# Experts of a mixture layer: every token through every expert, or tokens grouped by their chosen experts

## The chip, the core and the metric

The kernel runs on one core of a Trainium2 chip. The core has TensorE (PE, matrix products, with a separate record PEld for the loading of its stationary operand), VectorE (DVE), ScalarE (ACT), GpSimd (POOL), and SyncE (SP), which here only issues transfers. The metric is the device time of one execution in microseconds (us), median over runs.

## What is computed

Two transformer layers on `x` of 4 batches x 512 tokens x 256 features, all float32.

```python
x = x + attention0(layernorm(x))        # 16 heads of 128, window of 128
x = x + ffn0(layernorm(x))
x = x + attention1(layernorm(x))        # 16 heads of 16, batches of 512
x = x + ffn1(layernorm(x))              # ternary weights

def ffn0(x):                            # 2048 tokens, H=256, I=176, E=16, TOP_K=6
    shared_out = silu_and_mul(xf @ shared_w1.T) @ shared_w2.T     # 352 features
    probs = softmax(xf @ gate_w.T)
    routing_weights, selected = top_k(probs, 6)
    combine = zeros((T, E)).at[arange(T)[:, None], selected].add(routing_weights)
    gate_up = einsum('th,eoh->teo', xf, w1)
    act = silu_and_mul(gate_up)
    moe_out = einsum('te,tei,ehi->th', combine, act, w2)
    return moe_out + shared_out
```

The reference puts every token through all 16 experts and weighs ten of them with zero.

## The kernel before

The whole program is one stream of instructions for each engine, written out by hand, with a semaphore wait before each dependent step. Four stages follow each other: attention 0, the experts (ffn0), attention 1, and the ternary layer (ffn1). A float32 product is made of three float32r products of high and low parts (`split_product`, lines 1449 to 1451); ScalarE makes a high part by a copy, VectorE the low part by a subtraction.

**Experts, before.** The 16 experts' and the shared features (16 x 176 + 352 = 3168) are laid side by side and cut into 25 tiles of 128 features. For each of 4 batches and each tile, `expert_step` on TensorE does 12 matmuls that move 512 tokens (gate and up halves, two parts of 128 inputs, three products each, L1449 to L1451, `w1moe`) and 12 that move 256 output features (`w2moe`). ScalarE takes silu (L1298), VectorE multiplies by the up half (L941) and by the row of routing weights of that feature's expert (L951, `c_rows`), ScalarE and VectorE split the result (L1281, L955). `route` on VectorE computes the softmax and the best six of 16 (L900 to L917); a weight of zero stands for an expert that was not chosen. The routing weights go to memory and come back spread over partitions by transfers of SP (`spread_rows`). The layer norm of the next batch is done by `norm_stats` and `norm_apply` on VectorE in the middle of a batch. POOL only raises to the power -1/2 (L498). `first_heads` puts the turning, projections and splits of attention 1's first batch between the last batch's tiles.

**Attention 1, before.** `pair_step(b, n, ...)` handles pair n (0 to 7) of heads of batch b in 8 places i: a score matmul (L1722) whose maximum VectorE takes (L1027), a second score matmul (L1735) whose exponential ScalarE takes (L1370), and the products with the values (L1761). Work for the next batch is placed between: `norm_stats` of the next batch at n = 1; POOL's `norm_apply` (L598) and `add_bias` (L578); the turning of the normed tiles by `turn_chunk` at (n, i) = (3, 6) and (4, 0) (L1667); the low parts by POOL (`low_part`, L605) from `raw`; `project_tile(b + 1, 0, ...)` at (4, 5) and (5, 3), which waits for `raw_used`. The heads' rows go to memory and back, stacked, by SP (`keep_copies`, `stack_pair`).

The order inside POOL's loop over batches b of attention 1 is: low parts of the second tile of projections, `rstd`, `norm_apply`, `add_bias`, a weight transfer, `low_part` of the two chunks, low parts of the next batch's first tile, and the additions to `x_res` for the batch before.

Of the kernel before, what the change touches and what calls it, by code (L numbers as in the profile page):

```python
# [42 lines left out]
FEATS = EXPERTS * INTER + SHARED  # L43
FT = -(-FEATS // P)
ROUTE, ROUTED = 18, 17
SHARED_TILES = SHARED // P
WEIGHTED = FT - SHARED_TILES
C_RING = 3
SG_RING = 3
PIECE = 32  # L50
# [29 lines left out]
def build(nc, dram, out):  # L80
    with ExitStack() as ctx:
# [7 lines left out]
        copies, comb_rows = dram["copies"], dram["comb_rows"]  # L89
# [3 lines left out]
        xn = sb("xn", [P, TT, D])  # L93
# [46 lines left out]
        w1moe = [sb(f"w1moe_{part}", [P, FT, KT, 2, P], F32R, part_b) for part in ("hi", "lo")]  # L140
        w2moe = [sb(f"w2moe_{part}", [P, FT, D], F32R, part_b) for part in ("hi", "lo")]
        gate = sb("gate", [P, KT, 2, EXPERTS], F32R, part_b)
        w2_in = sb("w2_in", [P, 2, D], where=part_b)
        w1_in = yT[:].rearrange("p s (c h f) -> p s c h f", c=KT, h=2)
        c_rows = sb("c_rows", [P, C_RING, SEQ], where=part_b)
        sb("gap_b0", [P, 64], where=part_b)
        lg = sb("lg", [P, TT, EXPERTS], where=part_b)
        gmax = sb("gmax", [P, TT], where=part_b)
        gate_in = lg[:, 0:KT, :]
# [4 lines left out]
        gmark = sb("gmark", [P, TT, EXPERTS + 2], where=part_b)  # L154
        gexp = gmark[:, :, 0:EXPERTS]
        gmask = lg
        comb = sb("comb", [P, TT, PIECE], where=part_b)

        cT = xn[0:PIECE, 0:2, :].rearrange("p a d -> p (a d)")
        sb("gap_b1", [P, 256], where=part_b)  # L160
        sg = sb("sg", [P, SG_RING, SEQ], where=part_b)
        moe_act = [sb(f"moe_act_{part}", [P, 2, SEQ], F32R, part_b) for part in ("hi", "lo")]
        part_b.close()
# [54 lines left out]
        comb_kept = sem("comb_kept")  # L218
        c_loaded = [sem(f"c_loaded{i}") for i in range(C_RING)]
        moe_loaded = [sem(f"moe_loaded{i}") for i in range(2)]  # L220
        moe_high, moe_split = sem("moe_high"), sem("moe_split")
# [30 lines left out]
        comb_turned, comb_step = sem("comb_turned"), sem("comb_step")  # L252
        gate_exp = sem("gate_exp")
        gu_ready, silu_ready, gated_ready = sem("gu_ready"), sem("silu_ready"), sem("gated_ready")
        weighted = sem("weighted")
        act_high, act_ready, y_used = sem("act_high"), sem("act_ready"), sem("y_used")
# [38 lines left out]
        weighted_tile = lambda j: -1 if j == 0 else j - 2 if j >= 2 else None  # L295
        summed_tile = lambda j: j - 2 if j < 2 else j - 3 if j >= 3 else None
        sg_slot = lambda j: 1 if j % FT == FT - 1 else j % FT % SG_RING

        def slot_age(j):

            age = 1
            while sg_slot(j - age) != sg_slot(j):
                age += 1
            return age


        def owners(m):

            owner = [EXPERTS if f < SHARED else min((f - SHARED) // INTER, EXPERTS - 1) for f in range(m * P, m * P + P)]
            starts = [f for f in range(P) if f == 0 or owner[f] != owner[f - 1]]  # L310
            return [(owner[f], f, end) for f, end in zip(starts, starts[1:] + [P])]

        c_slot = lambda m: (m - SHARED_TILES) % C_RING

        def c_count(m):

            return 16 * sum(len(owners(i)) for i in range(SHARED_TILES, m + 1) if c_slot(i) == c_slot(m))

        C_COUNTS = [max(c_count(m) for m in range(SHARED_TILES, FT) if c_slot(m) == s) for s in range(C_RING)]

        def c_last(b, m):

            before = [i for i in range(SHARED_TILES, FT) if c_slot(i) == c_slot(m)]
            at = before.index(m)
            return b * WEIGHTED + before[at - 1] - SHARED_TILES + 1 if at else (b - 1) * WEIGHTED + before[-1] - SHARED_TILES + 1

# [31 lines left out]
        def _(sp):  # L358
# [34 lines left out]
            wait(sp, out0_added, BATCHES * TT)  # L393
            sp.dma_start(gate_in, dram["gate"]).then_inc(gate_loaded, 16)

            def keep_comb(b):

                sp.wait_ge(route_step, b * ROUTE + (3 + ROUTE))
                sp.dma_start(comb_rows[b], cT[0:EXPERTS + 1, :]).then_inc(comb_kept, 16)
                sp.wait_ge(comb_kept, 16 * (b + 1))  # L400

            def spread_rows(b, m):

                if b >= 1 or m >= SHARED_TILES + C_RING:
                    sp.wait_ge(weighted, c_last(b, m))
                for row, first, end in owners(m):
                    sp.dma_start(c_rows[first:end, c_slot(m), :],
                                 comb_rows[b, row].unsqueeze(0).to_broadcast((end - first, SEQ))
                                 ).then_inc(c_loaded[c_slot(m)], 16)
# [28 lines left out]
            for j in range(FT + 4):  # L438
                if j < FT:
                    if j >= 2:  # L440
                        sp.wait_ge(moe_split, j - 1)
                    sp.dma_start(w1_in[:, j % 2], dram["w1moe"][:, j]).then_inc(moe_loaded[j % 2], 16)
                    sp.dma_start(w2_in[:, j % 2, :], dram["w2moe"][:, j]).then_inc(moe_loaded[j % 2], 16)
                if j == SHARED_TILES + 4:
                    keep_comb(0)
                if j >= SHARED_TILES + 4:
                    spread_rows(0, j - 4)
            for b in range(1, BATCHES):
                keep_comb(b)
                for m in range(SHARED_TILES, FT):  # L450
                    if b == BATCHES - 1 and m == 12:
                        sp.wait_ge(gu_ready, b * FT + 11)
                        sp.dma_start(wqk1_in[:], dram["wqk1"]).then_inc(wqk1_loaded, 16)
                        sp.dma_start(wv1_in[:], dram["wv1"]).then_inc(wv1_loaded, 16)
                        sp.dma_start(wo1[:], dram["wo1"]).then_inc(c_rest_loaded, 16)
                        sp.dma_start(bo1[:], dram["bo1"].unsqueeze(0).to_broadcast((P, D))).then_inc(c_rest_loaded, 16)
                    spread_rows(b, m)
                    if b == BATCHES - 1:
                        if m == 21:
                            sp.wait_ge(rows_kept, 2 * 16)  # L460
                            keep_copies(0, 0)
                        if m == 22:
                            stack_pair(0, 0)
                            stack_pair(0, 1)
                        if m == 23:
                            keep_copies(0, 1)

# [19 lines left out]
        def _(pool):  # L487
# [82 lines left out]

            pool.wait_ge(out0_added, BATCHES * TT)
            for i in range(1, BATCHES + 1):
                rstd(i)

            def add_bias(b):
# [5 lines left out]
            pool.wait_ge(gu_ready, (BATCHES - 1) * FT + 21)  # L581
            nc.gpsimd.memset(v1[:], 0.0).then_inc(c_consts_ready, 1)
            pool.wait_ge(c_consts_ready, 1)
            nc.gpsimd.memset(v1[:].rearrange("p t (h c) -> p t h c", h=HEADS1)[:, :, :, HD1:HD1 + 1], 1.0
                             ).then_inc(c_consts_ready, 1)
            pool.wait_ge(gu_ready, (BATCHES - 1) * FT + 23)
            nc.gpsimd.memset(nm1[:], 0.0).then_inc(c_consts_ready, 1)
            pool.wait_ge(y_added, BATCHES * TT)
            pool.wait_ge(c_rest_loaded, 2 * 16)
            pool.wait_ge(xn_ready, BATCHES * TT + TT)  # L590
            add_bias(0)

            def norm_apply(i, b):

                pool.wait_ge(xn_turned, i * KT + 1)
                pool.wait_ge(ln_rstd, i + 1)
                for t in range(TT):
                    nc.gpsimd.tensor_scalar(xn[:, t, :], x_res[:, b * TT + t, :], bn_mv[:, t, 0:1], ln_rs[:, t:t + 1],  # L598
                                            ALU.subtract, ALU.mult).then_inc(xn_ready, 1)
# [25 lines left out]

            for b in range(BATCHES):
# [6 lines left out]
                if b == 0:  # L633
                    pool.wait_ge(gu_ready, BATCHES * FT)
                if b + 1 < BATCHES:
                    pool.wait_ge(xn_ready, i * TT + TT)
                    add_bias(b + 1)
                    name, dst = (("wm1", wm1), ("wm2", wm2), ("b1m", b1m))[b]
                    pool.dma_start(dst[:], dram[name]).then_inc(wd_loaded, 16)
                for c in range(KT):  # L640
                    low_part(b, 2 + c, [x[:, c, :] for x in xnT], xnT_high, i * KT + c + 1)
# [1331 lines left out]
```

## Time and profile before

| what | value |
|---|---|
| median of 3 runs | 1400.46 us (1398.41 to 1400.88) |
| span of the profiled execution, first to last instruction | 1395.9 us |
| granted TensorE clock, mean over the span | 0.982 of 2.4 GHz |
| TensorE busy | 1338.7 us, 96% |
| VectorE busy | 1053.6 us, 75% |
| ScalarE busy | 728.6 us, 52% |
| GpSimd busy | 484.1 us, 35% |
| experts' stage, in the timeline | about 592 to 1044 us |

The profile gives no separate time for the profiled execution itself; its span is 4.6 us under the median of the runs. Busy time of TensorE counts overlapping, modelled ends, so the spacing of the starts of matmuls, not the mean duration of one, tells what a matmul costs.

### The profile page before, as it was taken

To read this page: it belongs to the slowest core of one execution; us is meant where nothing else is said; L and a number is where in the kernel's file an instruction comes from. 1 tells how busy PE (TensorE), PEld (TensorE's weight loads), DVE (VectorE), ACT (ScalarE), POOL (GpSimd) and SP (SyncE) were. 2 spreads that over 40 slices of the span, in tenths; PEclk is the share of its full clock that TensorE was granted. 3 is DMA by queue.
4 is the path that set the end of the run, shared out by engine and by line. 5 is a ranking of instruction groups with operands and counts; after the bars stand their busy time and mean duration, and the time that the engine had idled before them with its cause. 6 is when DMAs were issued, how large, how long until landed. Compare 5 with 4: busy or idle time off the path is not lost.

```text
span 1395.9 us, 24045 instructions
## 1 busy us (share of the span) xinstructions
PE 1338.7 (96%) x8050; PEld 1068.4 (77%) x8050; DVE 1053.6 (75%) x2479; ACT 728.6 (52%) x1899; POOL 484.1 (35%) x687
## 2 busy tenths in 40 slices
PE   4799999999999999899999999999999999999898
PEld 3688988998899889778888888888884444444477
DVE  6889999999999999667755455454647878788455
ACT  4775566556555655444432332232325676766655
POOL 5766656665666576300000000000003141324121
PEclk9999999999999999999999999999996999999999
DMA  5200000000000000055411212112152343332001
GB/s 182 81 39 1 2 1 1 1 2 1 1 1 1 1 2 1 1 159 156 144 40 61 68 40 62 66 41 95 61 181 76 118 144 121 118 120 65 0 19 43
DMA packets 45781, 80.98 MB, mean 58 GB/s; under 512 B 5496, under 2 KB 13816, under 8 KB 45372
## 3 DMA queue, kind: packets, MB, share of 16 engines
q1 hardware_dynamic: 45052, 77.25, 17.1%
q0 software_dynamic: 608, 2.20, 0.5%
q8 instruction: 66, 1.08, 0.3%
q14 instruction: 55, 0.45, 0.1%
HBM read 64.70 MB, written 15.87 MB: 58 GB/s over the span
## 4 chain that ended last, share of the span: by engine, by line
PE 67%; DVE 13%; POOL 5%; issue 4%; ACT 2%; DMA 0%; DVEq 0%; SPq 0%; ACTq 0%; POOLq 0%
PE ps L1449 13%; PE ps L1451 13%; PE ps L1450 13%; PE ps L1722 5%; PE ps L1761 4%; PE ps L1536 3%; PE ps L1492 3%; POOL rope L539 2%; PE ps L1857 2%; DVE ssum L827 2%; POOL rms L537 2%; PE ps L1880 2%; DVE qkn L816 2%; DVE nmax L807 1%; DVE nm L1027 1%
## 5 line engine op out<-in xcount | busy, mean ns | idle before, releaser
L1027 DVE TENSOR_REDUCE nm<-ps 128x1 f32<-128x512 f32 x256 | 166.3, 684 | 46.0 <-PE ps L1722 45.5
L1370 ACT ACTIVATE pT<-ps 128x512 f32<-128x512 f32 x256 | 143.1, 599 | 66.3 <-PE ps L1735 64.5
L498 POOL TENSOR_TENSOR ln_rs<-ln_ve,minus_half 128x4 f32<-128x4 f32 x12 | 15.0, 1252 | 434.4 <-DVE ln_ve L688 434.4
L1449 PE MATMUL ps<-xnT_lo,w1moe_hi 128*128 128x512 f32 x400 | 160.0, 400 | 0.2 <-DVE sg L941 0.2
L1450 PE MATMUL ps<-xnT_hi,w1moe_lo 128*128 128x512 f32 x400 | 158.7, 397 | 0.0
L1451 PE MATMUL ps<-xnT_hi,w1moe_hi 128*128 128x512 f32 x400 | 158.7, 397 | 0.0
L941 DVE TENSOR_TENSOR sg<-ps,sg 128x512 f32<-128x512 f32 x100 | 69.0, 690 | 112.0 <-ACT sg L1298 111.7
L1281 ACT ACTIVATE moe_act_hi<-sg 128x512 fp32r<-128x512 f32 x100 | 63.2, 632 | 151.9 <-DVE sg L951 147.9
L539 POOL TENSOR_TENSOR rope<-rope 128x384 f32<-128x384 f32 x128 | 132.7, 1037 | 0.0
L1449 PE MATMUL ps<-wqkv_lo,xnT_hi 128*128 128x512 f32 x256 | 126.2, 493 | 6.7 <-DVE wqkv_lo L740 2.9
L1298 ACT ACTIVATE sg<-ps 128x512 f32<-128x512 f32 x100 | 59.6, 596 | 124.5 <-PE ps L1451 124.5
L1536 PE MATMUL ps<-qkT 128*128 128x128 f32 x896 | 121.6, 276 | 0.0
L955 DVE TENSOR_TENSOR moe_act_lo<-sg,moe_act_hi 128x512 fp32r<-128x512 f32 x100 | 69.1, 691 | 64.4 <-ACT moe_act_hi L1281 64.4
L1735 PE MATMUL ps<-qsm,kst 64*128 64x512 f32 x256 | 110.7, 486 | 3.8 <-ACT pT L1370 3.5
L1449 PE MATMUL ps<-w2moe_lo,moe_act_hi 128*128 128x256 f32 x400 | 113.5, 284 | 0.6 <-DVE moe_act_lo L955 0.6
L537 POOL TENSOR_TENSOR rms<-msq,minus_half 128x3 f32<-128x3 f32 x128 | 110.4, 863 | 10.0
L1451 PE MATMUL ps<-w2moe_hi,moe_act_hi 128*128 128x256 f32 x400 | 112.3, 281 | 0.0
L1450 PE MATMUL ps<-w2moe_hi,moe_act_lo 128*128 128x256 f32 x400 | 112.0, 280 | 0.0
L1536 PEld LDWEIGHTS ps<-qkT 128*128 128x128 f32 x896 | 111.0, 193 | 0.6
L1722 PE MATMUL ps<-kst,qst 64*128 64x512 f32 x256 | 104.8, 482 | 3.8 <-DVE nm L1027 3.5
L1207 ACT ACTIVATE rope<-ps 128x384 f32<-128x384 f32 x128 | 62.7, 490 | 85.3 <-PE ps L1451 85.0
L1192 ACT ACTIVATE probT<-ps 128x256 f32<-128x256 f32 x128 | 49.2, 384 | 109.3 <-PE ps L1565 81.3
(204 smaller groups left out, 3772.5 us busy)
## 6 DMA issues: line engine op xcount, KB each, us to landing
c_rows<-comb_rows SPq DMA_DIRECT2D x36, 256.0 KB, 3.2
copies<-qk_hi SPq DMA_DIRECT2D x32, 256.0 KB
qst<-copies SPq DMA_DIRECT2D x32, 256.0 KB, 2.7
kst<-copies SPq DMA_DIRECT2D x32, 256.0 KB, 3.0
yT<-in_w1moe SPq DMA_DIRECT2D x25, 256.0 KB, 2.6
x_res<-in_wqkv SPq DMA_DIRECT2D x8, 512.0 KB, 4.6
copies<-qk_lo SPq DMA_DIRECT2D x16, 256.0 KB
c_rows<-comb_rows SPq DMA_DIRECT2D x16, 224.0 KB, 3.0
```

The lines of the kernel that those rows point to most:

```text
L537: nc.gpsimd.tensor_tensor(rms[:, s, :], msq[:, s, :], minus_half[:, 0:3], ALU.pow).then_inc(rms_ready, 1)
L539: nc.gpsimd.tensor_tensor(rope1[:, s, :], rope1[:, s, :], rope2[:, s, :], ALU.add).then_inc(rotated, 1)
L941: V.tensor_tensor(sg[:, s, :], ps[:, 2 + j % 2, :], sg[:, s, :], ALU.mult).then_inc(gated_ready, 1)
L955: V.tensor_tensor(moe_act[1][:, m % FT % 2, :], sg[:, s, :], moe_act[0][:, m % FT % 2, :], ALU.subtract).then_inc(act_ready, 1)
L1027: V.tensor_reduce(nm1[:, n % 2, t, col:col + 1], ps[:, 1 + s1_slot(p), :], AX.X, ALU.max, negate=True).then_inc(s1_max, 1)
L1370: A(pT1[:, u % 2, 2 * (m % 2) + h, c, :], ps[:, 4 + e % 2, :], ACT.Exp, scale=SCALE1).then_inc(p1_ready, 1)
L1449: MM(out, left[0], right[1], start=first, stop=False, skip_group_check=True)
L1450: MM(out, left[1], right[0], start=False, stop=False, skip_group_check=True)
L1451: return MM(out, left[0], right[0], start=False, stop=last, skip_group_check=True)
L1536: ins = MM(bank[:, h, part, :], qkT[:, m % K_RING, h, :], qkT[:, (m if part else m - GROUPS) % K_RING, 2, :], start=not alone(m) and h == ...
L1722: MM(ps[:, 1 + s1_slot(p), :], qst[rows, n % STACK_RING, t * P:(t + 1) * P], kst[rows, n % STACK_RING, :], start=True, stop=True).then_inc ...
L1735: MM(ps[:, 4 + e % 2, :], kst[rows, m % STACK_RING, c * P:(c + 1) * P], qsm[rows, m % 2, :], start=True, stop=True).then_inc(st_ready, 1)
```

## The change

The experts' stage is rewritten around tiles of 128 tokens. A "unit" is one tile of 128 token rows with one set of 176 features (gate, up and down weights of one expert, or one half of the shared 352).

- First come 32 shared units: 16 token tiles x 2 halves. Then come 126 places of one expert each. The tokens form two groups: batch 0 (39 places) and batches 1 to 3 (87 places). The number of places is fixed when the program is built, so that each expert's tokens, rounded up to tiles of 128, always fit. The matmuls run over all 126 whatever the routing.
- `route` computes the best six as before; `count_ranks` counts, by matmuls with a triangle of ones, the place of each token within its expert; `place_tokens` makes from it the row number of each (token, choice) and the expert that owns each place.
- POOL scatters rows (256 features and 16 routing weights, 1088 bytes) to `x_rows` in memory by 96 indirect transfers of 128 rows (24 for group 0, 72 for group 1). SP loads each place's tile of rows (`load_rows`) and stores its result (`store_y`). POOL gathers the results back into `x_res` with 96 indirect transfers that add (24 for each batch).
- For a unit TensorE does: `gate_up` (6 matmuls that move 352 columns of weights), `turn_act` (2 transposes), `turn_row` (2 transposes, for a new row tile), `down` (5 matmuls that move 256 columns). Tokens are now the stationary side. From place 0 on, the address of the weights comes from a register that TensorE's queue loads from `owner_i` (`find_owner`).
- Weights of all 18 sets are kept in SBUF as high and low parts, split by ScalarE, VectorE and, for four experts, POOL, during the last steps of attention 0 and the shared units. Before, at the start, they are copied from one place of memory to another (`w_raw`), and `x_rows` is filled with zeros, while attention 0 runs.
- The projections of attention 1's first batch (`first_heads`, `project_tile`, `project_values`), with the transfers behind them (`keep_copies(0, ...)`, `stack_pair(0, ...)`), now come after the last unit, and so do the two memsets of `v1` and `nm1` on POOL.
- In attention 1, POOL's gathers for batches 2 and 3 stand between the weight transfer and `low_part` of b = 0 and 1; for b = 0 the statistics, turning and projections ahead move from n = 1, (3, 6), (4, 0), (4, 5), (5, 3) to n = 4, (5, 2), (5, 6), (6, 3), (7, 1).

The diff, cut to its core:

```diff
+PLACES = tuple((TOP_K * n + EXPERTS * (P - 1)) // P for n in GROUP_TOKENS)   # 39, 87
+SHARED_UNITS = SHARES * NTILES                                            # 32
+UNITS = SHARED_UNITS + SLOTS                                              # 158
 # SP
+            sp.dma_start(w_raw, dram["wexp"]).then_inc(w_copied, 16)
+            def load_rows(i):
+                if i in FIRST_SLOT:
+                    sp.wait_ge(scattered[g], 16 * TOP_K * len(tiles_of(g)))
+                if i >= XG_RING:
+                    sp.wait_ge(row_turned, NTILES + i - XG_RING + 1)
+                    sp.wait_ge(w_picked, i - XG_RING + 1)
+                sp.dma_start(xg[:, i % XG_RING, :], x_rows[group_at(i)][rows_at(i), :])
 # POOL
+            def scatter(g):
+                pool.wait_ge(index_ready, g + 1)
+                for t in tiles_of(g):
+                    for e in range(TOP_K):
+                        nc.gpsimd.indirect_dma_start(out=x_rows[g][:, :], out_offset=..., in_=rows_in(t), in_offset=None)
+            def gather(tiles):
+                for e in range(TOP_K):
+                    for t in tiles:
+                        if t >= TT or e >= 1:
+                            pool.wait_ge(gathered[t % TT], 16 * (TOP_K * (t // TT) + e))
+                        nc.gpsimd.indirect_dma_start(out=x_res[:, t, :], ..., compute_op=ALU.add)
+            rstd(3)
+            rows_apply(3)
+            scatter(0)
+            scatter(1)
...
+            pool.wait_ge(y_used, UNITS)
+            nc.gpsimd.memset(v1[:], 0.0).then_inc(c_consts_ready, 1)
...
             for b in range(BATCHES):
                 rstd(i)
                 norm_apply(i, (b + 1) % BATCHES)
                 if b + 1 < BATCHES:
                     add_bias(b + 1)
                     pool.dma_start(dst[:], dram[name]).then_inc(wd_loaded, 16)
+                if b + 2 < BATCHES:
+                    gather(range((b + 2) * TT, (b + 3) * TT))
                 for c in range(KT):
                     low_part(b, 2 + c, ...)
 # TensorE
+            for k in range(UNITS + 2):
+                if k < UNITS:
+                    gate_up(k)
+                if SHARED_UNITS <= k + 1 < UNITS:
+                    find_owner(k + 1)          # nc.tensor.value_load(owner_i[0:1, i:i + 1], ...)
...
+                if 0 <= k - 1 < UNITS:
+                    turn_act(k - 1)
+                if q is not None:
+                    turn_row(q)
+                if 0 <= k - 2 < UNITS:
+                    down(k - 2)
 # VectorE, in step k
+                    pick_weight(q - NTILES)    # tensor_tensor_reduce, 16 elements
+                    gated(k)                   # two scalar_tensor_tensor, 176 and 48 elements
+                    split_act(k - 1)           # 256
+                    split_row(q)               # 256
 # ScalarE, in step k
+                    keep_y(place_of(k - 3))    # 256
+                    silu(k)                    # 176
+                    keep_act(k - 1)            # 256
+                    keep_row(q)                # 256
```

## Rows read from the trace of the kernel before

**Rows 1.** Page, part 1: busy time of each engine, share, instructions.

```profile
PE 1338.7 (96%) x8050; PEld 1068.4 (77%) x8050; DVE 1053.6 (75%) x2479; ACT 728.6 (52%) x1899; POOL 484.1 (35%) x687
```

**Rows 2.** Stretches of the span: length, busy of five engines, clock, DMA share, GB/s.

```profile
592.00:1043.00 451.00, 446.50 (x2549) 388.23 (x2549) 257.66 (x526) 161.27 (x278) 8.50 (x7) 0.99 0.29 91
...
1118.00:1180.00 62.00, 60.91 (x369) 29.79 (x369) 47.26 (x86) 43.82 (x82) 18.17 (x15) 1.00 0.37 126
```

**Rows 3.** Timeline of TensorE inside an expert step (start us, length us).

```profile
1000.76 0.60 PE L1692 MATMUL ps<-ident,xn 128*128 128x128 f32 x4
1001.12 0.48 PE L1449 MATMUL ps<-xnT_lo,w1moe_hi 128*128 128x512 f32 x1
1001.43 0.40 PE L1450 MATMUL ps<-xnT_hi,w1moe_lo 128*128 128x512 f32 x1
1001.67 0.39 PE L1451 MATMUL ps<-xnT_hi,w1moe_hi 128*128 128x512 f32 x1
...
1004.00 0.28 PE L1449 MATMUL ps<-w2moe_lo,moe_act_hi 128*128 128x256 f32 x1
1004.11 0.28 PE L1450 MATMUL ps<-w2moe_hi,moe_act_lo 128*128 128x256 f32 x1
...
1005.42 0.39 PE L1449 MATMUL ps<-xnT_lo,wqk_hi 128*128 128x512 f32 x1
```

**Rows 4.** Groups of instructions by shape (count, busy us, mean ns, idle before).

```profile
L941 DVE TENSOR_TENSOR sg<-ps,sg 128x512 f32<-128x512 f32 x100 | 69.0, 690 | 112.0 <-ACT sg L1298 111.7
L924 DVE TENSOR_TENSOR x_res<-ps,x_res 128x256 f32<-128x256 f32 x16 | 5.7, 416 | 0.1
L740 DVE TENSOR_TENSOR wqkv_lo<-x_res,wqkv_hi 128x1024 fp32r<-128x1024 f32 x8 | 10.4, 1305 | 1.3 <-ACT wqkv_hi L1173 1.3
L1086 DVE SCALAR_TENSOR_TENSOR wt<-wm,whalf,wneg 128x512 fp32r<-128x512 f32 x8 | 6.7, 836 | 0.0
L1298 ACT ACTIVATE sg<-ps 128x512 f32<-128x512 f32 x100 | 59.6, 596 | 124.5 <-PE ps L1451 124.5
L1166 ACT ACTIVATE xnT_hi<-ps 128x256 fp32r<-128x256 f32 x16 | 6.1, 384 | 7.9 <-PE ps L1468 7.9
```

**Rows 5.** Timeline of VectorE: first and last of one batch's routing, 23 instructions.

```profile
602.75 0.28 DVE L900 TENSOR_REDUCE lg<-ps 128x64 f32<-128x128 f32 x1
...
606.18 0.23 DVE L917 TENSOR_TENSOR comb<-lg,gprob 128x64 f32<-128x64 f32 x1
```

**Rows 6.** Timeline at the joint of the experts and attention 1.

```profile
1042.94 0.96 PE L1722 MATMUL ps<-kst,qst 64*128 64x512 f32 x3
...
1048.51 3.07 DVE L1027 TENSOR_REDUCE nm<-ps 128x1 f32<-128x512 f32 x5
...
1050.56 1.11 PE L1747 MATMUL ps<-ident,nm 128*128 128x128 f32 x4
```

**Rows 7.** Timeline of POOL in attention 1, batch b = 0.

```profile
1059.23 4.85 POOL L598 TENSOR_SCALAR xn<-x_res,bn_mv,ln_rs 128x256 f32<-128x256 f32 x4 [0.20 <-POOL ln_rs L498]
1064.22 2.37 POOL L578 TENSOR_TENSOR x_res<-x_res,bo 128x1024 f32<-128x1024 f32 x1
1066.53 0.67 POOL L639 DMA_DIRECT2D wm<-in_wm  x1
1073.44 1.28 POOL L605 TENSOR_TENSOR xnT_lo<-raw,xnT_hi 128x512 fp32r<-128x512 f32 x1 [6.24 <-ACT raw L1356]
1075.93 1.30 POOL L605 TENSOR_TENSOR xnT_lo<-raw,xnT_hi 128x512 fp32r<-128x512 f32 x1 [1.21 <-ACT raw L1356]
```

**Rows 8.** Timeline of TensorE, b = 0: turning, projection ahead, two pairs' turns.

```profile
1071.11 1.12 PE L1667 MATMUL ps<-ident,xn 128*128 128x128 f32 x4
...
1078.99 0.50 PE L1449 MATMUL ps<-xnT_lo,wqk_hi 128*128 128x512 f32 x1
...
1083.60 0.63 PE L1747 MATMUL ps<-ident,nm 128*128 128x128 f32 x4 [0.23 <-DVE otok L1056]
...
1090.73 0.66 PE L1747 MATMUL ps<-ident,nm 128*128 128x128 f32 x4
```

**Rows 9.** DMA issues: queue, count, KB each, median us from issue to landing.

```profile
qst<-copies SPq DMA_DIRECT2D x32, 256.0 KB, 2.7
kst<-copies SPq DMA_DIRECT2D x32, 256.0 KB, 3.0
b1m<-in_b1m POOLq DMA_DIRECT2D x1, 4.0 KB, 2.5
```

More of the change, by code:

```diff
@@ L293, in with_older @@
             return m // STEPS * OLDER_STEPS + max(m % STEPS - GROUPS + 1, 0)
[L295 to L325, printed above, removed]
+        def row_of(k):
+            return k // SHARES if k < SHARED_UNITS else NTILES + k - SHARED_UNITS
@@ new lines, in build @@
+        tiles_of = lambda g: range(0, TT) if g == 0 else range(TT, NTILES)
+        rows_in = lambda t: xn[:, t, :] if t < TT else late_rows[:, t - TT, :]
+        stores_of = lambda g, s: len([i for i in range(FIRST_SLOT[g] + PLACES[g]) if i % 2 == s])
+        LINKS_BEFORE = lambda b: 2 + LINKS * b
+        LN1_AT = UNITS - 30
+        NORM_AT = lambda b: 6 * (b - 1)
+        ROUTE_AT = lambda b: 2 * TT * b + 7
+        HIGH_AT = {0: 2, 1: 3, 2: 4, **{4 + 2 * n: 5 + n for n in range(EXPERTS - 5)}}
@@ L328, in s1_slot @@
+        LOW_BY_POOL = (5, 7, 9, 11)
+        LOW_BY_DVE = {k: e for k, e in HIGH_AT.items() if e >= 5 and e not in LOW_BY_POOL}
+        NEXT_AT = lambda b: 4 if b == 0 else 1
+        TURN_AT = lambda b: ((5, 2), (5, 6)) if b == 0 else ((3, 6), (4, 0))
+        AHEAD_AT = lambda b: ((6, 3), (7, 1)) if b == 0 else ((4, 5), (5, 3))
+        TURN1_AT = LN1_AT + 9
         def s1_slot(p):
@@ L436, in stack_pair @@
                                  ).then_inc(stacked[n % STACK_RING], 16)
[L438 to L466, printed above, removed]
+            sp.wait_ge(rows_kept, 2 * 16)
+            keep_copies(0, 0)
+            stack_pair(0, 0)
+            stack_pair(0, 1)
+            keep_copies(0, 1)
             for b in range(BATCHES):
@@ new lines, in _, with low_heads @@
+            for s in range(2):
+                pool.wait_ge(y_stored[s], 16 * stores_of(0, s))
+            gather(tiles_of(0))
+            def low_heads(count, w, w_in):
+                pool.wait_ge(wc_high, count)
+                nc.gpsimd.tensor_tensor(w[1][:].rearrange("p c f -> p (c f)"), w_in[:], w[0][:].rearrange("p c f -> p (c f)"),
+                                        ALU.subtract).then_inc(wc_split, 1)
+            low_heads(1, wqk1, wqk1_in)
+            low_heads(2, wv1, wv1_in)
@@ L1042, in pair_step @@
                                 dve.wait_ge(raw_used, raw_before(2))
+                            else:
+                                for t in range((b + 1) * TT, (b + 2) * TT):
+                                    dve.wait_ge(gathered[t % TT], 16 * TOP_K * (t // TT + 1))
                             dve.wait_ge(xn_ready, i_next * TT)
@@ L1353, in keep_raw @@
+            act.wait_ge(y_used, UNITS)
+            for n in range(4):
+                split_tile(0, n // 2, n % 2, 6 + n % 2, False)
+            act.wait_ge(c_consts_ready, 2)
+            for half in range(2):
+                keep_values(0, half, False, 6 + half)
             def keep_raw(b, off):
@@ new lines, in gate_up @@
+            def gate_up(k):
+                q, out = row_of(k), ps[:, 2 + k % 2, 0:GU]
+                pe.wait_ge(row_split, q + 1)
+                if k < SHARES:
+                    pe.wait_ge(w_split_d, k + 1)
+                if k == SHARED_UNITS:
+                    pe.wait_ge(w_split_d, SHARES + EXPERTS - len(LOW_BY_POOL))
+                    pe.wait_ge(w_split_p, 2 * len(LOW_BY_POOL))
+                if k >= 2:
+                    pe.wait_ge(gated_ready, k - 1)
+                for c in range(KT):
+                    x = [x[:, q % 2, c * P:(c + 1) * P] for x in xT]
+                    high, low = (weights_of(k, part * HIGH + c * GU, GU) for part in range(2))
+                    MM(out, x[0], low, start=c == 0, stop=False, skip_group_check=True)
+                    MM(out, x[1], high, start=False, stop=False, skip_group_check=True)
+                    ins = MM(out, x[0], high, start=False, stop=c == KT - 1, skip_group_check=True)
+                ins.then_inc(gu_ready, 1)
```

912 lines of the change are left out of this document (565 added, 347 removed).

## Prediction, made before the changed kernel was run

> **What bounds it now.** I read the busy shares first [rows 1], then the stretches [rows 2], then the timeline of one expert step [rows 3], then the groups by shape for prices [rows 4]. The reader is to see that TensorE is the bound nearly everywhere: 1338.7 us busy. The experts' stage takes 451 us, TensorE busy for 446.5 of them at clock 0.99, while VectorE has 258 and POOL 8.5 [rows 2]. So an expert step costs what its matmuls cost. Inside it one 512-column matmul follows another after 0.233 us (ten of them from 1001.67 to 1004.00), a 256-column one after 0.118 (twelve from 1004.00 to 1005.42), and a transpose after 0.09 (four from 1000.76 to 1001.12); the first matmul behind transposes takes 0.08 more (0.31) [rows 3]. 12 x 0.233 + 12 x 0.118 = 4.2 us, times 100 steps = 421 us: the stage, less its routing products, turns and first heads.
>
> **TensorE's work after.** A place costs 6 matmuls of 352 columns (352/512 x 0.233 = 0.16 each, 0.96), 5 of 256 (0.59), 4 transposes (0.36) and one step behind transposes (0.08): 2.0 us. 126 places: 252 us. Shared units have half as many row turns: about 1.85, 32 of them 59 us, and the routing products of 16 tiles as before, some 9 us. Together 320 us against 421 + 9: by matmuls alone 110 us are saved. What follows is what eats them.
>
> **Shared units: VectorE paces them.** Its prices from [rows 4]: 0.42 for 256 columns out of PSUM, 0.69 for 512, 1.31 for 1024, so 0.15 + 0.00105 per column; a neighbour hides about 0.05 of each. Per unit: `gated` 0.34 + 0.20, `split_act` 0.42, half a `split_row` and half an addition 0.42 together: 1.38, less overlap 1.2; 32 of them 38 us. Eleven weight splits of 960 and 256 columns: 1.5 each, 16.5. Four routings: 3.7 us each for the chain of 23 small operations [rows 5], with the rank copies 16. Statistics of three batches 6, placement of group 0 5. Sum 81 us in 32 units, over TensorE's 68. Single steps hold up to 4 us of it and others almost none, where TensorE sets the pace, so I take 95 (bounds: 68, TensorE alone, and 149, the two one after the other). The first unit can start at 596. ScalarE's and VectorE's splits inside the last ten attention steps cost 4 us (0 to 8). Shared units end at 695. Placement of group 1 (192 and 1392 elements wide) adds 8 on VectorE: 703.
>
> **A place's pace.** VectorE: pick 0.2, `gated` with a pointer scalar (0.84 against 0.69 at 512 columns [rows 4]) 0.75, two splits 0.84: 1.8, less overlap 1.6. ScalarE: three copies of 0.38 and a silu of 0.32 [rows 4]: 1.46. Both fit under 2.0, but the round `turn_row`, `keep_row`, `split_row`, next `turn_row` stands behind silu, `keep_act`, `gated` and `split_act`: it closes about 2.1 us after `gate_up` ends, where TensorE would want it at 2.2. Nothing is left over for the queue of TensorE, which loads a register and works out seven weight addresses per place. The trace of before has no register load and no such address. Bounds: nothing, if it runs ahead of the array, and, if it doesn't, one transfer's round trip: 2.5 us from issue to landing of 4 KB [rows 9], added to each place. The queue does run ahead by part of a unit, so I take 0.3, nearer the first: 2.3 us a place, 290 us. The Trainium skill (DMA: Bandwidth & Descriptors, section Latency and other measured facts) gives `tensor_load` a floor of about 0.6 us; added whole it would make an estimate of 2.6 us a place and a result 38 us later, hidden it would change nothing.
>
> **Indirect transfers.** The trace has none. The nearest row is a plain POOL transfer, 0.67 us on its queue [rows 7]; an indirect one also reads 128 indices and builds an address for each, so c = 1.05 us each, between 0.67 and 2.0 (three times the plain one). Group 0's 24 are issued behind `rows_apply(3)`, about unit 19, and end at 681: just in time. Group 1's 72 start at 711 and have landed at 711 + 75.6 + 3 = 790; TensorE wants the first such tile 37 places after 703, at 788: a wait of 2. The last `down` is then at 703 + 290 + 2 = 995.
>
> **The joint.** Before, projections and stacked rows of attention 1's first batch lay between expert tiles; now they follow: two projections 2.8, split 1.3, six transfers issued and landed 5, two stacked loads 4: 13 us until the first score matmul (9 to 18), at 1008. Before, this matmul was at 1042.9 but the pair crawled beside the last additions: its first turn was at 1050.6 [rows 6]. A clear pair needs 6.5 us for it (nine reductions of 0.61 and a matmul), so before counts as 1044. So far: 36 us gained.
>
> **What comes back in attention 1.** A gather is 6 rounds of 4 transfers, each waiting for the round before to land: 6 x max(4c, 3) = 25 us. It now stands on POOL between the weight transfer and `low_part` [rows 7], and behind `low_part` wait TensorE's projections ahead (`raw_used`). Before, 4.85 + 2.37 + 0.67 were enough and POOL then idled 6.24. b = 0: from normed tiles to low parts now 2.4 + 0.7 + 25 + 2.6 = 31; TensorE is at its projection 8.5 us after the turn (7.9 before [rows 8]): 22 us of wait. The norm itself, moved from n = 1 to n = 4 with its turn at (5, 2), has 8.5 us where statistics, power and norm need 12.5: 4 more. b = 1: the same 31, with 14 us of room from norm to (4, 5): 17. Sum 43 us, on the path, since TensorE is busy 60.9 of 62 us here [rows 2] and has nothing else in its queue. Batch 1's gather (25 us from the last unit) is needed only at n = 4, some 30 us into attention 1.
>
> **Sum.** -36 + 43 = +7 us: span 1403, and with the 4.6 us around it 1407.
>
> **Rivals.** (1) As above: 1407; with c 0.85 to 1.3 and a pace of 2.15 to 2.45 it runs from about 1375 to 1435. (2) Both unknowns cheap: a place costs the matmuls' 2.0 and an indirect transfer the plain 0.67. The first pair starts at 695 + 8 + 252 + 13 = 968, 76 gained; a gather is 6 x 3 = 18 at most, 16 if it lands in 2.5 [rows 9], waits 13 + 4 + 8 = 25: 1350. For it speaks that TensorE goes from block to block without a gap in [rows 3], its queue ahead of it. (3) The queue of TensorE sets the pace: at 3.0 us a place, 88 us more than (1) less the 2 us of scatter wait: 1493. It decides from 2.4 us on. For it: nothing in the round has slack. (4) Indirect transfers cost 2.0: group 1 waits 70 us, the first pair starts at 1076, a gather takes 48, waits 89: 1521. Against it: only 0.67 for a plain one. (5) That the matmuls do not fall is excluded: their number is fixed in the program.
>
> **How the numbers follow.** Chances: (1) 0.37, (2) 0.30, (3) 0.24, (4) 0.09. Time: that of (1), 1407. Range 1345 to 1500: it takes in (2) and (3) at their stated prices and leaves out (4) and the far ends; (1)'s own range is 1375 to 1435. Within 0.2% (2.8 us, about what the runs can tell apart) lies 0.06 of (1); 0.12 of (1) and all of (2) are faster: 0.42; slower 0.52.
>
> **What would show it.** Spacing of the last matmul of successive `gate_up` in places: 2.3 if right, 2.0 for (2), 3 with TensorE idle for "issue" for (3). POOL's indirect transfers: spacing 1.05 in the scatters. A hole in TensorE's line before the first place of group 1: 2 us, or 70. The first L1722-like score matmul at 1008. Holes of 20 us ahead of the projections ahead in b = 0 and 1, released by POOL's low part. I am wrong if the register load stalls the array, if VectorE paces the places too, or if transfers landing late (three row buffers, 3 us each) hold the row turns.

## The result and the profile after

The kernel with grouped tokens takes 1495.12 us (median of 4 runs, 1489.66 to 1495.59); the kernel before, on the same chip, 1400.67. The ratio is 1.0673, 95% interval 1.0654 to 1.0692. The profiled execution has a span of 1491.8 us against 1395.9 before: 96 us more, where I forecast 7.

The page's first part, busy time by engine, answers to [rows 1]:

```profile
PE 1265.1 (85%) x7972; PEld 1015.3 (68%) x7972; DVE 1060.4 (71%) x3060; ACT 800.8 (54%) x2281; POOL 765.0 (51%) x906
```

TensorE lost 74 us of work and the kernel became longer, so TensorE now idles for 227 us where it idled for 57. POOL has 281 us more. Who TensorE waits for, from 600 us on (total us, times, longest):

```profile
PE ps L1668 <- POOL xnT_lo L707: 70.6, 2, 35.6
PE ps L1884 <- DVE xnT_lo L1047: 53.3, 28, 29.6
PE ps L2000 <- DMA kst<-copies: 28.7, 3, 15.6
PE ps L1810 <- DMA yT<-xs: 7.9, 1, 7.9
...
PE ps L1932 <- POOL xn L700: 3.7, 1, 3.7
```

The second row is put down to VectorE's split, but its longest, 29.6 us, is the first place of group 1, whose input row wasn't scattered yet: the split is only the last link. Of the rest, 11.8 us lie in the shared units and 11.9 in the places. TensorE's timeline shows where each wait lies (L1884 is the turn in a place, L2000 the scores, L1932 `turn_chunk`, L1668 a projection):

```profile
781.84 0.41 PE L1884 MATMUL ps<-ident,act_in 128*128 128x128 f32 x2
...
813.70 0.66 PE L1884 MATMUL ps<-ident,act_in 128*128 128x128 f32 x2 [29.65 <-DVE xnT_lo L1047]
...
841.26 0.41 PE L1884 MATMUL ps<-ident,act_in 128*128 128x128 f32 x2
843.50 0.41 PE L1884 MATMUL ps<-ident,act_in 128*128 128x128 f32 x2
845.66 0.41 PE L1884 MATMUL ps<-ident,act_in 128*128 128x128 f32 x2
...
1014.06 0.28 PE L1909 MATMUL ps<-wex,xnT_hi 128*128 x1
...
1037.82 6.00 PE L2000 MATMUL ps<-kst,qst 64*128 64x512 f32 x10 [15.63 <-DMA kst<-copies]
...
1085.42 1.09 PE L1932 MATMUL ps<-ident,xn 128*128 128x128 f32 x4 [3.72 <-POOL xn L700]
...
1135.44 0.79 PE L1668 MATMUL ps<-xnT_lo,wqk_hi 128*128 128x512 f32 x1 [35.62 <-POOL xnT_lo L707]
...
1160.69 0.79 PE L2000 MATMUL ps<-kst,qst 64*128 64x512 f32 x1 [7.59 <-DMA kst<-copies]
...
1235.47 0.79 PE L1668 MATMUL ps<-xnT_lo,wqk_hi 128*128 128x512 f32 x1 [35.01 <-POOL xnT_lo L707]
```

The places shown are 2.2 us apart (841.26, 843.50, 845.66). The last `down` is at 1014, the first score matmul 24 us later, and in the second attention two waits of 35 us stand before projections. POOL's timeline has what it did meanwhile: group 1's first and last scatter, then the queue of batch b = 0 that answers to [rows 7]:

```profile
713.07 0.96 POOL L645 DMA_INDIRECT xs<-late_rows,index  x1 [25.59 <-DVE index L1145]
...
807.00 0.96 POOL L645 DMA_INDIRECT xs<-late_rows,index  x1 [0.31 <-issue]
...
1087.68 0.66 POOL L755 DMA_DIRECT2D wm<-in_wm  x1
1088.65 1.67 POOL L656 DMA_INDIRECT x_res<-ys,index  x1 [0.31 <-issue]
1090.62 1.56 POOL L656 DMA_INDIRECT x_res<-ys,index  x1 [0.30 <-issue]
...
1131.33 1.54 POOL L656 DMA_INDIRECT x_res<-ys,index  x1 [0.30 <-issue]
1132.32 3.06 POOL L707 TENSOR_TENSOR xnT_lo<-raw,xnT_hi 128x512 fp32r<-128x512 f32 x2
```

Twenty-four gathers hold the queue from 1088.65 on at one each 1.85 us, "issue" between them: POOL waits for no landing, it is the issuing itself. The low parts that TensorE wants stand right behind. The groups by line give the prices (busy us, mean ns; to each come 0.30 us to the next):

```profile
L656 POOL DMA_INDIRECT x_res<-ys,index x96 | 149.0, 1552 | 54.7 <-issue 26.4 <-DMA ys<-y_out 19.1 <-DMA x_res<-ys,index 9.2
L645 POOL DMA_INDIRECT xs<-late_rows,index x72 | 70.9, 985 | 49.6 <-DVE index L1145 25.6 <-issue 24.0
```

So a scatter costs 1.27 us most of the time (0.96 + 0.30; a few take longer, up to 2.13 us for the issue, which makes the mean in group 1 1.32) and an accumulating gather 1.85 us. One thing more, in stretches of 20 us (length, PE, PEld, DVE, ACT, POOL, granted clock, DMA share, GB/s):

```profile
1040.00:1060.00 20.00, 13.81 (x38) 7.17 (x37) 12.96 (x21) 5.81 (x10) 13.28 (x10) 0.50 0.84 187
...
1100.00:1120.00 20.00, 0.00 (x0) 0.00 (x0) 0.00 (x0) 0.00 (x0) 16.85 (x11) 0.59 0.53 72
1120.00:1140.00 20.00, 4.50 (x11) 2.65 (x11) 0.87 (x2) 1.53 (x4) 13.73 (x10) 0.50 0.38 52
1140.00:1160.00 20.00, 12.27 (x49) 6.29 (x49) 7.96 (x14) 7.44 (x15) 2.17 (x2) 0.76 0.34 103
...
1180.00:1200.00 20.00, 20.00 (x138) 10.24 (x132) 14.53 (x24) 14.39 (x27) 17.60 (x14) 1.00 0.70 186
...
1220.00:1240.00 20.00, 4.53 (x12) 2.82 (x12) 0.69 (x1) 1.51 (x3) 13.71 (x10) 0.50 0.39 52
```

From 1100 to 1120 only POOL works. And TensorE comes back from each hole at half clock (0.50, that is 1.2 GHz): the projection at 1135.44 takes 0.79 us where the first one of such a block took 0.50 in [rows 8]. Between two holes it gets back to 1.00 (1180 to 1200). A hole costs more than its length.

### The profile page after: what moved, and what is told of

The parts are those of the page before. It is cut to its first block, busy times and chain, and to the rows that moved or that the text cites. A ratio compares the mean times of both kernels' runs of the same rounds, so it can differ in the third digit from the quotient of the medians.

```text
span 1491.8 us, 27686 instructions
## 1 busy us (share of the span) xinstructions
PE 1265.1 (85%) x7972; PEld 1015.3 (68%) x7972; DVE 1060.4 (71%) x3060; ACT 800.8 (54%) x2281; POOL 765.0 (51%) x906
## 4 chain that ended last, share of the span: by engine, by line
PE 42%; POOL 19%; DVE 15%; issue 7%; DMA 4%; ACT 3%; SPq 1%; DVEq 0%; ACTq 0%; POOLq 0%
POOL xs L645 6%; POOL x_res L656 5%; PE ps L2000 4%; PE ps L2039 3%; PE ps L1668 3%; PE ps L1755 3%; PE ps L1670 3%; PE ps L1669 3%; POOL rope L587 2%; PE ps L1711 2%; DVE ssum L945 2%; PE ps L2135 2%; POOL rms L585 2%; PE ps L1842 2%; PE ps L1843 2%
## 5 line engine op out<-in xcount | busy, mean ns | idle before, releaser
L656 POOL DMA_INDIRECT x_res<-ys,index x96 | 149.0, 1552 | 54.7 <-issue 26.4
L1040 DVE SCALAR_TENSOR_TENSOR act_in<-ps,w_col,sg 128x176 f32<-128x176 f32 x252 | 72.5, 329 | 127.3 <-ACT sg L1494 126.6
L2000 PE MATMUL ps<-kst,qst 64*128 64x512 f32 x256 | 110.4, 509 | 30.0 <-DMA kst<-copies 28.7
L1668 PE MATMUL ps<-wqkv_lo,xnT_hi 128*128 128x512 f32 x256 | 126.2, 493 | 7.0 <-DVE wqkv_lo L858 2.7
L2000 PEld LDWEIGHTS ps<-kst,qst 64*128 64x128 f32 x256 | 46.4, 209 | 104.4 <-DVE nm L1230 44.7
L1884 PE MATMUL ps<-ident,act_in 128*128 128x128 f32 x316 | 65.0, 288 | 54.6 <-DVE xnT_lo L1047 53.3
L1442 ACT ACTIVATE yT<-ps,nmax 128x128 f32<-128x128 f32 x256 | 92.6, 375 | 24.4 <-DVE nmax L925 24.3
L1511 ACT ACTIVATE y_out<-ps 128x256 f32<-128x256 f32 x126 | 48.7, 387 | 104.4 <-DMA ys<-y_out 91.5
L909 DVE TENSOR_TENSOR yT<-yT,rsums 128x256 f32<-128x256 f32 x112 | 102.1, 911 | 2.6
L1670 PE MATMUL ps<-wqkv_hi,xnT_hi 128*128 128x512 f32 x256 | 102.8, 402 | 0.0
L1669 PE MATMUL ps<-wqkv_hi,xnT_lo 128*128 128x512 f32 x256 | 102.3, 400 | 0.0
L1711 PE MATMUL ps<-parted,v 128*128 128x256 f32 x384 | 99.2, 381 | 2.0 <-POOL parted L573 1.6
```

The costliest lines, as they stand in the source:

```text
L656: nc.gpsimd.indirect_dma_start(out=x_res[:, t, :], out_offset=None, in_=y_rows[group][:, :], in_offset=bass.IndirectOffsetOnAxis(ap=index[ ...
L1668: MM(out, left[0], right[1], start=first, stop=False, skip_group_check=True)
L1669: MM(out, left[1], right[0], start=False, stop=False, skip_group_check=True)
L1670: return MM(out, left[0], right[0], start=False, stop=last, skip_group_check=True)
L1711: ins = MM(ps[:, 6, 0:2 * P], v0[:, (m if part else m - GROUPS) % V_RING, :], parted[:, r, part].rearrange("p h f -> p (h f)"), start=part ...
L2000: MM(ps[:, 1 + s1_slot(p), :], qst[rows, n % STACK_RING, t * P:(t + 1) * P], kst[rows, n % STACK_RING, :], start=True, stop=True).then_inc ...
```

## Experiments

Eleven kernels ran, in four sittings, each beside the kernel before (1397 to 1398.8 us there). 1.0673 for the changed kernel is 1491 to 1493 us in those sittings. "Of before" means the ratio to the kernel before.

**1. No gathers in the second attention.**

```diff
-                if b + 2 < BATCHES:
-                    gather(range((b + 2) * TT, (b + 3) * TT))
```

VectorE's wait for these gathers ahead of the statistics goes with them; batches 2 and 3 lack the experts' part.

> The 48 gathers of batches 2 and 3 are left out, so the routed experts' part is missing from these two batches. Theory (the indirect transfers cost POOL 1.85 us each and stand ahead of the low parts that TensorE waits for): both waits of 35.6 us for the low parts go, and the later wait for the stacked heads (7.6 us at 1160) with them; 1495 - 71 - 5 = about 1420 (1408 to 1430). Rival (the stage is long because TensorE runs at the lower clock and the heads' copies are late, and the low parts' wait only replaces those): the waits move to the stacked heads, and the time stays above 1455.

Measured 1417.28 us (1415.92 to 1418.32), 1.0144 of before [1.0127, 1.0161]: 74 us less. The rival falls. What remains among TensorE's waits is 28.3 us for the stacked heads and the hole between the groups.

**2. A fixed expert for each place.**

```diff
-                return wex[:, bass.ds(owner_of[place_of(k)], 1), start:start + size].rearrange("p a f -> p (a f)")
+                return wex[:, place_of(k) % EXPERTS, start:start + size]
```

with the register load of `find_owner` taken out.

> Each place takes the weights of a fixed expert (place number modulo 16) instead of the owner's, with no register load on TensorE's queue; so the output of the places is of another expert, while every matmul, transfer and wait keeps its size. Theory (a place is bound by the chain of its engines at 2.2 us, the register load is hidden): 1495, within 5. Rival (the register load and the addresses worked out from it set the pace, as the prediction's rival 3 had it): TensorE's places fall to 2.0 us or below, 126 x 0.2 = 25 us or more gained, 1470 or less.

Measured 1485.96 us (1484.38 to 1488.13), 1.0636 of before [1.0619, 1.0654], against 1.0673 [1.0654, 1.0692] with the load: some 5 us of the kernel's time, 0.04 a place, and the two intervals touch. The turns in group 1's places run from and to (first and last start, us), changed kernel and then this one:

```profile
L1884 PE MATMUL ps<-ident,act_in x180: 270/273/447, 813.7 to 1011.5; 128*128 128x128 f32 x180
```

```profile
L1883 PE MATMUL ps<-ident,act_in x180: 269/272/446, 814.8 to 1007.0; 128*128 128x128 f32 x180
```

With the register 197.8 us, without it 192.2: 0.06 a place. In group 0 the places gain 3 us as well, but lose them again, as the scatter sets when group 1 begins: the wait ahead of it grows from 29.6 to 33.1 us. From the start of one place's `gate_up` to the next's the median is 2.10 us with the register and 2.00 without. So the register and the addresses cost a place about 0.07 us, not the 0.3 of the forecast and not the 1.0 of rival (3). Rival (3) of the prediction had the right time, 1493, for a wrong reason.

**3. Half of the second scatter.**

```diff
-                    for e in range(TOP_K):
+                    for e in range(TOP_K if g == 0 else TOP_K // 2):
```

and the wait for it in `load_rows` likewise.

> Only the first 3 of each token's 6 choices are scattered in the second group (36 of 72 transfers), so the other places of it hold zeros; all else keeps its size. Theory (the hole of 30 us between the two groups of places is POOL's issue of 72 transfers at 1.27 us): the scatter ends 36 x 1.27 = 46 us earlier, the hole goes, 1495 - 30 = 1465 (1460 to 1470). Rival (the hole is the landing of the rows or the wait for the owners of the places, not the issue): it shrinks by less than half, 1480 or more.

Measured 1460.26 us (1458.12 to 1461.42), 1.0444 of before [1.0427, 1.0462]: 31 us less. The waits on the turn of a place fall from 53.3 us (longest 29.6) to 20.5 (longest 2.5). The hole is POOL's issue.

**4. The same gathers in pieces.** Every gather stays; those of batches 2 and 3 come from a list, a few at a time, and the statistics, turns and projections ahead move to later pairs to make room:

```diff
+            def piece(count):
+                for _ in range(count):
+                    if late:
+                        gather_one(*late.pop(0))
...
                         low_tile(b, 4 + which, b + 1, 0, which)
+                        if b == 0:
+                            piece((2, 6)[which])
-        NEXT_AT = lambda b: 4 if b == 0 else 1
+        NEXT_AT = lambda b: (4, 3, 3, 1)[b]
```

> The same 96 gathers, but those of batches 2 and 3 are cut into pieces of 2 to 7 transfers between POOL's other tasks of the second attention, and the statistics, turns and next projections of batches 1 and 2 come later to make room. Theory (only the place of the gathers on POOL's queue costs): the two waits of 35.6 us shrink to under 10 us together, 1430 (1418 to 1445). Rival (the transfers themselves disturb the heads' copies and stacked loads wherever they stand): waits for the stacked heads take the place of a third or more of it, 1455 or more.

Measured 1447.6 us (1442.93 to 1451.28), 1.0368 of before [1.0349, 1.0386]: 44 us less, a time between the theory's range and the rival's. TensorE's waits in it:

```profile
PE ps L2021 <- DMA kst<-copies: 32.7, 4, 12.8
PE ps L2021 <- DVE nm L1251: 16.5, 3, 8.8
```

The low parts are gone from the list; 16.5 us for row maxima are new. There VectorE stands at the statistics of the next batch until its last gathers have landed, and the maxima wait behind it; its own waits (1020 to 1400) have this row:

```profile
DVE spare L1271 <- DMA x_res<-ys,index: 16.2, 2, 9.4
```

**5. Gathers that don't add.** One word off, `compute_op=ALU.add`.

> The gathers overwrite their rows of x_res in place of adding to them, so of a token's six outputs only the last one fetched is kept. Number, size and place of the transfers stay. Theory A (the addition is what makes a gather's issue 1.55 us where a scatter's is 0.96): the issue falls to about 1.0, each of the two waits for the low parts from 35.5 to 22, 1495 - 27 = 1468, and a little more from a shorter first gather before the second attention. Theory B (a gather's issue is long for its direction, memory to rows of x_res): the issue stays at 1.55 us and the time at 1495, within 6.

Measured 1457.81 us (1456.46 to 1461.22), 1.0425 of before [1.0402, 1.0448]: 35 us less. The group by line:

```profile
L656 POOL DMA_INDIRECT x_res<-ys,index x96 | 91.2, 950 | 61.3 <-issue 24.8 <-DMA ys<-y_out 20.3 <-DMA x_res<-ys,index 16.1
```

950 ns, as a scatter. The addition is 0.60 us of POOL's time for each transfer, 58 us over the kernel; the two waits fell from 35.6 and 35.0 to 45.9 together.

**6. The gathers at the joint behind the heads' copies.**

```diff
+            pool.wait_ge(copies_kept[0], KEPT_COPIES)
             gather(range(TT, 2 * TT))
```

> One wait is added on POOL: the 24 gathers of batch 1, which stand at the joint to the second attention, start only when the first six copies of the heads have landed. Theory (the gathers' own traffic makes these copies land 9 to 12 us late, and the first score matmul waits 15.6 us for the stacked heads): that wait falls to about 5 us, 1495 - 10 = 1485 (1481 to 1489), while the gathers, now ending at about 1072, are still in time for the statistics at 1079. Rival (the copies take as long by themselves, the joint is a chain of two DMA trips): no change, within 3 of 1495, or slower by the later gathers.

Measured 1498.26 us (1497.09 to 1504.18), 1.0722 of before [1.0692, 1.0751]: nothing gained, some 6 us worse. TensorE's waits between 1010 and 1140:

```profile
PE ps L2001 <- DMA kst<-copies: 15.0, 2, 8.8
PE ps L2001 <- DVE nm L1231: 11.8, 1, 11.8
```

The mechanism was right (the first wait for stacked heads 15.6 -> 8.8), but the gathers end later (the last is issued at 1077.1 and no longer at 1067.0), their last landing holds VectorE at the statistics for 12.7 us until 1081.1, and 11.8 us of maxima take the place. The theory's "still in time" was wrong.

**7. Two and two batches.** Groups of equal size, 63 places each; batch 1's gather under the places, the rest in pieces and, as in experiment 6, behind the first copies of the heads, statistics and turns back where they were before:

```diff
-GROUP_OF = (0, 1, 1, 1)
+GROUP_OF = (0, 0, 1, 1)
-        NEXT_AT = lambda b: 4 if b == 0 else 1
+        NEXT_AT = lambda b: 1
```

> The groups are batches 0 and 1, and 2 and 3 (63 places each, 126 in all as now). The gathers of batches 0 and 1 then stand under the second group's places, and those of 2 and 3 follow the first copies in pieces of 1 to 10 transfers between POOL's tasks; statistics, turns and projections are back where the kernel before has them. Theory by its sum: the hole between the groups (30 us, and 8 us at their first loads) goes, but 48 transfers x 1.27 = 61 us must be issued ahead of the first place, from about 674 to 735, which leaves TensorE idle for about 42 us where it was 38; the joint gives 11 us, the waits for the low parts 70, those for the stacked heads another 10: 1495 + 4 - 91 = 1408 (1398 to 1425). Rival (pieces only move the loss to the stacked heads and the row maxima, as with the pieces alone, which ended at 1448): 1435 or more.

Measured 1420.01 us (1417.82 to 1425.47), 1.016 of before [1.0131, 1.0189]: 12 above the sum, within its range. Idle ahead of the first place is 42.1 us, as worked out; 16.4 us for row maxima were not in the sum.

**8. Only batch 0's gather left.** Experiment 1 with batch 1's gather, the one at the joint, out too.

> The gathers of batches 1, 2 and 3 are all left out (their tokens lack the routed experts' part); that of batch 0 stays. Against the version that leaves out batches 2 and 3 alone (1417) only the 24 transfers at the joint to the second attention go. Theory (the wait of 13.7 us for the stacked heads at the joint is the heads' copies landing late beside these transfers, and so are the later waits for them): the joint goes back to 13 us from the last down matmul to the first score matmul, 11 us less, and about 5 of the later waits, 1417 - 15 = 1402 (1396 to 1408). Rival (the joint is as long by itself): 1412 or more.

Measured 1403.0 us (1399.34 to 1406.14), 1.0039 of before [1.0027, 1.0052]. SyncE's queue, the sixth copy of the heads and the first stacked load behind it, changed kernel and then this one:

```profile
1021.34 2.54 SPq L495 DMA_DIRECT2D copies<-qk_hi  x1
1033.14 0.33 SPq L507 DMA_DIRECT2D qst<-copies  x1
```

```profile
1022.34 1.36 SPq L495 DMA_DIRECT2D copies<-qk_hi  x1
1028.73 0.33 SPq L507 DMA_DIRECT2D qst<-copies  x1
```

From copy to load 11.8 us beside the gathers, 6.4 without. The joint falls from 24 us to 16.5 (1015.68 to 1032.13), not to 13. Experiment 1, which differs from this one by the joint's gathers alone, lies between: 10.0 us from copy to load, a joint of 21.9. So contention is 5.4 to 7.3 us, some two thirds of the excess over 13, and the rest is the chain of two transfers.

**9. The same and half of the second scatter.**

> As the run before, and of the second group only 3 of each token's 6 rows are scattered. Theory (the losses add up: 31 us for the hole between the groups, measured alone, 74 for the gathers of batches 2 and 3, measured alone, and some 15 for those at the joint): 1493 - 31 - 74 - 15 = 1373 (1365 to 1381), which is under the kernel before. Rival (a part of these was the same time, as TensorE's clock or another wait would make it): 1385 or more.

Measured 1373.1 us (1372.24 to 1373.74), 0.982 of before [0.9804, 0.9837]. The losses add up as single ones do, and with them out the kernel is 1.8% faster than before; but 108 of the 192 indirect transfers, and the results that hang on them, are missing from it.

**10. Experiment 7, tuned.** Statistics of batches 2 and 3 one pair later, all 24 transfers ahead of them (`NEXT_AT = lambda b: 2 if b in (1, 2) else 1`).

> The version with groups of two and two batches and the gathers in pieces, its statistics of batches 2 and 3 one pair later and the pieces moved so that all 24 transfers of a batch are issued before them. Theory (TensorE's 16 us of waiting for row maxima there is VectorE held at the statistics by the last gathers' landing): 1420 - 10 = 1410 (1405 to 1415). Rival (TensorE then waits for the low parts or the turns, which now stand closer to the statistics): 1418 or more.

Measured 1403.43 us (1399.66 to 1414.46), 1.0055 of before [1.0024, 1.0086]: by the ratios 15 us less than experiment 7, more than the 10 expected; single runs spread from 1399.66 to 1414.46. Its waits:

```profile
PE ps L1832 <- DMA yT<-xs: 42.0, 1, 42.0
...
PE ps L2022 <- DMA kst<-copies: 15.4, 4, 8.3
PE ps L2022 <- DVE nm L1252: 4.3, 2, 2.9
```

One wait is left that matters: 48 scatters ahead of the first place. From 1100 to 1180 the clock is 1.00 throughout.

**11. Routing of batch 1 closed up.** Its links follow each other in four units in place of ten.

```diff
+        CALM, QUICK = (0, 1, 2, 3, 5, 6, 7, 8, 9), (0, 1, 1, 1, 2, 2, 2, 3, 4)
```

> The version before (groups of two and two batches, gathers in pieces, 1403) with the routing of batch 1 closed up: the links that are spread over ten units of the shared expert, one a unit, follow each other within three to four units, so the places of group 0 are known and POOL's first 48 scatters can start 5 units of 2.1 us earlier, at about 651 in place of 661. Theory (the first place waits for POOL's issue of 48 x 1.27 us and for nothing else, 42 us; the waits that the closer chain puts on TensorE lie ahead of that hole and cost nothing): 1403 - 9 = 1394 (1390 to 1397), under the kernel before. Rival (POOL's own norms and weight parts, which end at 652, or the shared units hold the start): 1400 or more.

Measured 1401.51 us (1398.73 to 1406.97), 1.0033 of before [1.0017, 1.005]: the theory's 1394 is missed, and the time is the rival's, 1400 or more. The scatters do start earlier, at 652.56 and no longer at 661.30, right behind POOL's own norms, as the rival had it, but run slower at first (up to 1.74 us each), and the first place starts at 719.68, 6.8 us earlier. Of these the median keeps 2 to 3, which the two intervals can't tell from nothing. This version, with every gather and scatter in it, is within 0.5% of the kernel before, and no version that computes everything was faster than that.

## Why the prediction was wrong, step by step

**Sign and range held; the size didn't.** +7 us was forecast, +96 came. The step that failed is "c = 1.05 us each" for an indirect transfer, and above all "A gather is 6 rounds of 4 transfers, each waiting for the round before to land: 6 x max(4c, 3) = 25 us". Measured: 1.27 to 1.32 for a scatter, 1.85 for a gather, so 6 x 4 x 1.85 = 44.5 us, and the waits that the sum put at 22 + 17 us were 35.6 + 35.0. Of the missing 89 us this is 19 ahead of group 1's first place and 32 in the second attention. Most of the rest are terms put at nothing: the gathers' traffic beside the heads' copies at the joint (5 to 7), later waits for stacked heads (13) and the slower clock (15). One c stood for two operations; the addition (0.60 us, experiment 5) was not costed at all. My upper bound of 2.0 held both, and I should have kept two prices.

- **TensorE's work, pace of a place.** The matmuls' 2.0 us is right (experiment 2's median). The mean pace is right in number, 2.3 us forecast and measured, and lucky in its reason: 126 places 290 forecast, 91 + 201 = 292 measured (691.1 to 782.1, 813.7 to 1014.3). In group 1's places TensorE is as good as full, clock 0.99, as in [rows 2] (length, busy of five engines, clock, DMA share, GB/s):

```profile
814.00:1010.00 196.00, 189.99 (x1333) 174.48 (x1332) 123.78 (x536) 113.07 (x357) 49.15 (x32) 0.99 0.55 143
```

  The 0.3 above 2.0 was put on the queue: experiment 2 finds 0.07 there. The waits for VectorE's split make 0.1 (11.9 us over 126 places), the projections and turns of the first heads among the last places a little, and the rest isn't isolated. The Trainium skill (DMA: Bandwidth & Descriptors, section Latency and other measured facts) gives `tensor_load` a floor of 0.6 us; experiment 2 shows nearly all of it hidden here.
- **Shared units.** 703 forecast for the first place, 691 measured, the wait of 7.9 us for its row included. So I had VectorE's work too long by 20, and group 0's scatter, forecast to end at 681 "just in time", was issued until 687.5 and cost 7.9 of them.
- **Group 1's scatter.** 2 us of wait forecast, 30 measured. Start 711 forecast, 713 measured; the issue of 72 took 95 us (713.1 to 808.0, a mean of 1.32 each) and not 75.6; and the places were there 6 us sooner. Experiment 3 gives 31 us back.
- **The joint.** 13 us forecast, 24 measured: 5 to 7 of it the gathers' traffic (experiment 8), 3.5 the trips by themselves. I had written that batch 1's gather "is needed only at n = 4", and didn't ask what it collides with.
- **Attention 1.** 43 us forecast, 102 measured (1037.8 to 1491.8, against 1044 to 1395.9). The place and the releaser were right, b = 0 and b = 1 behind POOL's low part. Put 44.5 for 25 and the waits become 22 + 19.5 = 41 and 17 + 19.5 = 36; measured 35.6 and 35.0. The norm's wait, 4 forecast, is 3.7. Not forecast: 13 us more for stacked heads (5.5 and 7.6; 8 of them stay in experiment 8, without any gather there), and 15 us that no wait holds. They are longer matmuls. The clock between 1040 and 1240 is 1.00 in one of ten stretches of 20 us (1180 to 1200), where before it is in all from 1080 on, and TensorE's busy time for the same work, from the first score matmul to the end, goes from 331.7 to 346.4 us (first row before, second after):

```profile
1042.90:1395.90 353.00, 331.73 (x1911) 183.00 (x1910) 254.63 (x485) 226.40 (x406) 97.27 (x66) 0.95 0.25 82
1037.80:1491.80 454.00, 346.40 (x1898) 189.42 (x1898) 253.68 (x480) 226.68 (x406) 191.75 (x128) 0.83 0.35 88
```

  In experiment 8, which has only short waits there, it is 336.2 us at 0.92. No run varies the clock alone.

The ledger against the forecast span of 1403: places 12 earlier, their pace +2, scatter +28 (the last `down` so at 1014 and not 995, +19 with rounding), joint +11, attention +59: 1403 + 89 = 1492, and the span is 1491.8.

**The rivals.** (4) was the nearest in mechanism: its price of 2.0 is the gather's, and for the gather it gave 48 us (44.5). It got 1521 because it priced the scatters at 2.0 too. (3) had the time and the wrong mechanism. (2) was right that the queue costs next to nothing, and wrong that places follow each other at the matmuls' 2.0: experiment 9, which leaves out more of the transfers than (2) makes cheap, ends at 1373 and not at 1350. Its first score matmul comes at 998.9 where (2) had 968; its places take 290.5 us (691.7 to 982.2) and not 252.

What stays open: whether another order of the routing and the shared units could take away the 42 us ahead of the first place without paying them elsewhere; experiment 11 took 7 of them, and the median kept 2 to 3.

## What to carry to other kernels

Price each indirect transfer by its issue on POOL (here 1.27 us plain, 1.85 us adding), and multiply by the number before anything else: 192 of them are some 300 us of one engine. Then ask what is queued behind them; 48 transfers in two blocks cost 74 us (experiment 1), while in pieces, each behind a task that somebody waits for, they left TensorE under 20 us of waits for heads and maxima (experiment 10). Where TensorE stops for tens of microseconds, count the slow restart with the hole.

## What the runs showed of the hardware

- Addition in an indirect transfer costs the issuing engine: 1552 ns with it, 950 without, the same 128 rows of 1 KB (experiment 5).
- Indirect transfers that run beside plain ones slow both: six copies of 256 KB took from the last issue to the next dependent load 11.8 us (10.0 in experiment 1) beside 24 gathers, 6.4 without (experiment 8); and the 24 gathers took 51 us there (1017.5 to 1068.5), POOL waiting between them for landings, against 44 us behind 1088.65.
- A value loaded to a register and the weight addresses worked out from it cost TensorE some 0.07 us a place, where a place without them is 2.0 us (experiment 2).
- POOL issues a scatter in 0.96 us most of the time, but in up to 2.13 in the changed kernel (at 714.33) and up to 1.74 in a stretch of experiment 11 (652 to 680); the cause was not tried.
- TensorE starts at half clock after a hole: 0.50 from 813.7 to 816 behind 29.6 us of waiting, 1.00 again from 818 on; 0.50 from 1135 to 1145 behind 35.6 us, 1.00 from 1150 to 1155.
